# Expert weights cast to bf16 in DRAM ahead of the expert stage, loads guarded by slot, and a combine with more tiles

### What does this kernel compute?

```python
def layer(x):                                   # x: [4, 2048, 2048] f32
    h = layernorm(x)
    Q, K, V = split(h @ W_in.T + b_in)          # W_in [6144, 2048]
    Q, K = rope(Q), rope(K)                     # first 1024 features
    A = sum over tokens of (K / |K|) * V        # one row of 2048 per batch
    x = x + (A * Q) @ W_out.T + b_out + h
    ...
    h = layernorm(x)
    logits = h @ gate_w.T                       # 8 experts
    top_w, top_i = top_k(logits, 2); top_w = softmax(top_w)
    y = sum of the two experts: top_w * (h @ expert_w[e] + expert_b[e])
    return x + y
```

### Which lines change?

While the V and Q weights are loaded (weight tiles 18 to 47), GpSimd also issues 56 DRAM-to-DRAM transfers, each casting half of one expert's weights of one chunk from f32 to bf16 into `e_wb`: experts 4 to 7 of chunk 0, and all experts of chunks 1, 2 and 3. Experts 4 to 7 of chunk 0 are then loaded by ScalarE's queue once the output projection's last group is done; before, GpSimd issued them at that point and between the gathers. Loads of chunks 1 to 4 become indirect: for experts 0 to 5 one is issued at an early slot (2, 5, 8, 11, 14, 17) and one at the old late slot; the index of one of the two is out of bounds, by where the expert's rows end in this routing, and so moves nothing. Chunk 4 is still cast at its load. Eight gathers are issued ahead of the first slot and the rest one per slot. There are four staging tiles, not three, three tiles of `x1` for the combine, not two, and the bias rows are added up to two tiles ahead; the bias row tile is single, not double.

The diff, without the packing of small tiles in SBUF and the semaphore lists:

```diff
--- before.py
+++ after.py
@@ -34,8 +34,14 @@
 CO = [0, 416, 832, 1248, 1664]
 NC = len(WC)
 RS = 16 * 416 * 2
-REL = [7, 15, 17, 18, 19, 20, 21, 22]
-NSTG = 3
+EARLY = [2, 5, 8, 11, 14, 17]
+LATE = [7, 15, 17, 18, 19, 20, 21, 22]
+CAST = [(0, e) for e in range(4, NE)] + [(c, e) for c in (1, 2, 3) for e in range(NE)]
+PIECES = [(c, e, h) for c, e in CAST for h in range(2)]
+NSTG = 4
+NXC = 3
+BIAS = [2, 5, 8, 10, 13, 16, 18, 21]
+BIAS_L = [1, 3, 5, 6, 8, 10, 12, 14]
 
 
 KORD = [0, 4, 1, 5, 2, 6, 3, 7, 8, 9, 10, 11, 12, 13, 14, 15]
@@ -77,9 +83,7 @@
         self.b_col = inp("b_col", [128, 48])
         self.b_o = inp("b_o", [1, D])
         self.g_w = inp("g_w", [128, ND * NE])
-        e_wa = inp("e_wa", [4, NE, 128, ND * 416])
-        e_wl = inp("e_wl", [NE, 128, ND * 384])
-        self.e_w = [e_wa[c] for c in range(4)] + [e_wl]
+        self.e_w = [inp(f"e_w{c}", [NE, 128, ND * WC[c]]) for c in range(NC)]
         self.e_b = inp("e_b", [NE, D])
         self.y = nc.dram_tensor("y", [TO, D], F32, kind="ExternalOutput").ap()
 
...
@@ -122,40 +126,35 @@
         E = B + 200 * K
         self.oh = sb("oh", [128, 2 * NTO, 128], BF16, E)
         self.stg = [sb(f"stg{i}", [128, 416], F32, E + 1664 * i) for i in range(NSTG)]
-        E += 1664 * NSTG
-        self.xc = [sb(f"xc{i}", [128, 416], F32, E + 1664 * i) for i in range(2)]
-        self.y0 = sb("y0", [128, 416], F32, E + 1664 * 2)
-        self.y1 = sb("y1", [128, 416], F32, E + 1664 * 3)
+        Z = E + 1664 * NSTG
+        self.xc = [sb(f"xc{i}", [128, 416], F32, Z + 1664 * i) for i in range(NXC)]
...
 
         self.x1d = nc.dram_tensor("x1d", [TO, D], F32).ap()
         self.x2d = nc.dram_tensor("x2d", [TO, D], BF16).ap()
         self.yd = [nc.dram_tensor(f"yd{c}", [2 * TO, WC[c]], F32).ap() for c in range(NC)]
+        self.e_wb = [nc.dram_tensor(f"e_wb{c}", [NE, 128, ND * WC[c]], BF16).ap() for c in range(4)]
...
@@ -218,6 +224,10 @@
 
     def ps_tr(self, i):
         return self.ptr[i][:, :].bitcast(BF16)
+
+    def landed(self, c, e):
+
+        return 16 * (5 + (1 if e < 4 else 0) + c * (2 if e < len(EARLY) else 1))
 
     def bank_free(self, te, G):
 
@@ -397,9 +407,12 @@
             W = WC[c]
             G = G_E + c * NS + j
             ps = self.ps[G % NB]
-            e = 7 if j == 8 else j
             if j < 7 or j == 8:
-                te.wait_ge(self.d_w[buf(e)], 16 * (6 + c))
+                e = 7 if j == 8 else j
+                if c == 0 and e >= 4:
+                    te.wait_ge(self.d_first[e], 16)
+                else:
+                    te.wait_ge(self.d_w[buf(e)], self.landed(c, e))
             if c == 0:
                 te.wait_ge(S("trea"), j + 1)
                 te.wait_ge(S("treb"), j + 1)
@@ -421,11 +434,11 @@
             if m == 0:
                 te.wait_ge(S("gT"), 1)
             if t == 0:
-                te.wait_ge(self.d_eb[c % 2], 16 * (c // 2 + 1))
+                te.wait_ge(self.d_eb, 16 * (c + 1))
             if m >= 3:
                 te.wait_ge(S("bmr"), m - 2)
             bank = (self.psm, self.ptr[0], self.ptr[1])[m % 3]
-            te.matmul(bank[:, 0:WC[c]], self.gT[:, t, :], self.eb[c % 2][:, 0:WC[c]],
+            te.matmul(bank[:, 0:WC[c]], self.gT[:, t, :], self.eb[:, 0:WC[c]],
                       start=True, stop=True).then_inc(S("bm"), 1)
 
         transpose3(0)
@@ -441,10 +454,12 @@
                         tr = te.transpose(self.psm[:, :].bitcast(BF16)[0:NE, t * 128:(t + 1) * 128],
                                           sm["gbf"][:, t, :], sm["ident"][:, :])
                     tr.then_inc(S("gtr"), 1)
-                if c > 0 and 2 <= j <= 16 and j % 2 == 0:
-                    bias((c - 1) * NTO + (j - 2) // 2)
-        for t in range(NTO):
-            bias((NC - 1) * NTO + t)
+                if 0 < c < NC - 1 and j in BIAS:
+                    bias((c - 1) * NTO + BIAS.index(j))
+                if c == NC - 1 and j in BIAS_L:
+                    bias((c - 1) * NTO + BIAS_L.index(j))
+                if c == NC - 1 and j >= 15:
+                    bias(c * NTO + j - 15)
 
 
     def act(self, s):
...
@@ -589,6 +604,10 @@
             s.activation(out=self.stg[n % NSTG][:, 0:WC[c]], in_=self.ps[G % NB][:, 0:WC[c]],
                          func=AF.Copy).then_inc(S("yev"), 1)
 
+        s.wait_ge(S("mm"), G_E)
+        for e in range(4, NE):
+            s.wait_ge(self.d_pc[e], 32)
+            s.dma_start(out=self.wbuf(buf(e), 0), in_=self.e_wb[0][e]).then_inc(self.d_first[e], 16)
         s.wait_ge(S("dif"), 1)
         s.activation(out=sm["wgt"][:, :, :], in_=sm["dif"][:, :, :], func=AF.Sigmoid).then_inc(S("wgt"), 1)
         untranspose3(0)
@@ -615,6 +634,10 @@
                         op0=ALU.is_lt)
         v.tensor_scalar(out=sm["low"][:, NE:2 * NE, :], in0=sm["t88"][:, :, :], scalar1=0.0, scalar2=None,
                         op0=ALU.is_le)
+        for e in range(NE):
+            v.memset(sm["early"][:, e:e + 1], float(EARLY[e] + 1 if e < len(EARLY) else 0))
+        v.tensor_scalar(out=sm["wrow"][:, :], in0=sm["iota_e"][:, :], scalar1=128.0, scalar2=sm["iota_p"][:, 0:1],
+                        op0=ALU.mult, op1=ALU.add)
         v.memset(sm["eps"][:, :], LN_EPS)
         v.memset(sm["ones"][:, :], 1.0).then_inc(S("ident"), 1)
 
...
@@ -873,6 +897,13 @@
         v.drain()
         v.tensor_add(out=sm["tab"][:, 0:NS], in0=sm["cj"][:, :], in1=sm["st"][:, :]).then_inc(S("tab"), 1)
         v.tensor_add(out=sm["dst"][:, :], in0=sm["dst0"][:, :], in1=sm["inv"][:, :]).then_inc(S("dst"), 1)
+        v.tensor_tensor(out=sm["skip"][:, 0, :], in0=sm["se"][:, NE:2 * NE], in1=sm["early"][:, :], op=ALU.is_gt)
+        v.tensor_tensor(out=sm["skip"][:, 1, :], in0=sm["se"][:, NE:2 * NE], in1=sm["early"][:, :], op=ALU.is_le)
+        v.drain()
+        for k in range(2):
+            o = v.scalar_tensor_tensor(out=sm["wid"][:, k, :], in0=sm["skip"][:, k, :], scalar=4096.0,
+                                       in1=sm["wrow"][:, :], op0=ALU.mult, op1=ALU.add)
+        o.then_inc(S("wid"), 1)
 
         v.tensor_sub(out=sm["dif"][:, :, 0:1], in0=sm["top"][:, :, 0:1], in1=sm["top"][:, :, 1:2])
         v.tensor_sub(out=sm["dif"][:, :, 1:2], in0=sm["top"][:, :, 1:2],
@@ -897,16 +928,20 @@
                               in_=self.psm[:, :].bitcast(BF16)[0:NE, :].rearrange("p (a b) -> p a b", a=8)
                               ).then_inc(S("gT"), 1)
 
-        def combine(m):
-
-            c, t = m // NTO, m % NTO
-            W = WC[c]
+        def add_bias_rows(m):
+
+            W = WC[m // NTO]
             bank = (self.psm, self.ptr[0], self.ptr[1])[m % 3]
-            xc = self.xc[m % 2]
-            v.wait_ge(self.d_xc[m % 2], 16 * (m // 2 + 1))
+            xc = self.xc[m % NXC]
+            v.wait_ge(self.d_xc[m % NXC], 16 * (m // NXC + 1))
             v.wait_ge(S("bm"), m + 1)
             v.scalar_tensor_tensor(out=xc[:, 0:W], in0=bank[:, 0:W], scalar=1.0, in1=xc[:, 0:W],
                                    op0=ALU.mult, op1=ALU.add).then_inc(S("bmr"), 1)
+
+        def combine(m):
+            c, t = m // NTO, m % NTO
+            W = WC[c]
+            xc = self.xc[m % NXC]
             v.wait_ge(self.d_yl, 32 * (m + 1))
             v.drain()
             v.scalar_tensor_tensor(out=xc[:, 0:W], in0=self.y0[:, 0:W], scalar=sm["wgt"][:, t, 0:1],
@@ -915,13 +950,18 @@
             v.scalar_tensor_tensor(out=xc[:, 0:W], in0=self.y1[:, 0:W], scalar=sm["wgt"][:, t, 1:2],
                                    in1=xc[:, 0:W], op0=ALU.mult, op1=ALU.add).then_inc(S("cmb"), 1)
 
-        for m in range((NC - 1) * NTO):
-            combine(m)
+        for c in range(NC - 1):
+            add_bias_rows(c * NTO)
+            add_bias_rows(c * NTO + 1)
+            for t in range(NTO):
+                combine(c * NTO + t)
+                if t + 2 < NTO:
+                    add_bias_rows(c * NTO + t + 2)
         W = WC[NC - 1]
+        v.wait_ge(self.d_fx, 16 * NTO)
         for t in range(NTO):
             m = (NC - 1) * NTO + t
             bank = (self.psm, self.ptr[0], self.ptr[1])[m % 3]
-            v.wait_ge(self.d_fx[t], 16)
             v.wait_ge(S("bm"), m + 1)
             v.scalar_tensor_tensor(out=self.fin[t][0][:, :], in0=bank[:, 0:W], scalar=1.0,
                                    in1=self.fin[t][0][:, :], op0=ALU.mult, op1=ALU.add).then_inc(S("bmr"), 1)
@@ -957,6 +997,14 @@
             if seq < 32:
                 return G_V + (seq - 16) * 4 + 4
             return G_Q + (seq - 32) * 2 + 2
+
+        left = list(PIECES)
+
+        def piece():
+            c, e, h = left.pop(0)
+            n = ND * WC[c] // 2
+            g.dma_start(out=self.e_wb[c][e, :, h * n:(h + 1) * n],
+                        in_=self.e_w[c][e, :, h * n:(h + 1) * n]).then_inc(self.d_pc[e], 16)
 
         for seq in range(48):
             if seq < 3:
@@ -975,6 +1023,10 @@
             if seq == NR - 1:
                 g.dma_start(out=sm["gw"][:, :, :].rearrange("p a b -> p (a b)"),
```

(183 more changed lines are left out.)

### What did one profiled run look like?

The page is one execution under the profiler, slowest core; times in us unless marked ns, Lnnn a source line. Parts: engine busy times, 40 slices in busy tenths (PEclk is TensorE's granted clock), DMA queues, the critical chain, the costliest instruction groups (busy, mean ns, idle before and its releaser), DMA issues.

```text
span 1472.0 us, 17689 instructions; the slowest of 8 cores (1445.7 to 1472.0 us)
## 1 busy us (share of the span) xinstructions
PE 1129.1 (77%) x5880; PEld 555.2 (38%) x5880; DVE 429.0 (29%) x912; ACT 296.9 (20%) x361; POOL 194.8 (13%) x248
## 2 busy tenths in 40 slices
PE   2898999999999999966992709957835684585493
PEld 1444444444444444423441406623412342242251
DVE  4555223355444442023664101101100100120134
ACT  4566144400000022213432103301100100110010
POOL 2000100000000000000001502312210321221131
PEclk9999999999999999987996759989976896797696
DMA  9933712236256180098425994697799899879967
GB/s 240 245 121 112 115 34 39 44 86 98 35 98 97 34 141 15 10 214 245 175 94 137 220 228 97 127 173 184 173 176 177 188 179 174 197 177 181 198 188 226
DMA packets 55121, 209.39 MB, mean 142 GB/s; under 512 B 9111, under 2 KB 29751, under 8 KB 45184
## 3 DMA queue, kind: packets, MB, share of 16 engines
q0 software_dynamic: 24224, 129.60, 47.2%
q1 hardware_dynamic: 30816, 78.68, 17.5%
HBM read 271.21 MB, written 45.09 MB: 215 GB/s over the span
## 4 chain that ended last, share of the span: by engine, by line
PE 46%; DMA 37%; DVE 5%; issue 4%; another core or an unknown queue 3%; ACT 2%; DVEq 2%; SPq 2%; POOL 0%; ACTq 0%; POOLq 0%
PE ps L264 36%; DMA yd<-stg,dst 12%; DMA y<-xc 12%; DMA y<-yd 5%; PE ps L414 4%; PE ps L312 3%; DMA x<-x_all 3%; DMA xs<-x_all 3%; PE ptr L391 1%; SPq L1114 1%; DVE bn L746 1%; DVEq L753 1%; DMA xg<-x2d,idx 1%; DVE xc L915 1%
## 5 line engine op out<-in xcount | busy, mean ns | idle before, releaser
L264 PE MATMUL ps<-xlnT,wr 128*128 128x512 bf16 x2560 | 560.3, 381 | 14.2 <-ACT xlnT L471 14.2
L414 PE MATMUL ps<-ring,xg 128*128 x1840 | 384.4, 373 | 126.6 <-DMA ring<-e_wa 90.2
L264 PEld LDWEIGHTS ps<-xlnT,wr 128*128 128x128 bf16 x2560 | 251.0, 98 | 318.7 <-issue 23.3
L414 PEld LDWEIGHTS ps<-ring,xg 128*128 128x128 bf16 x1840 | 192.8, 106 | 305.6 <-issue 198.0
L1021 POOL DMA_INDIRECT yd<-stg,dst x115 | 116.6, 1014 | 476.5 <-ACT stg L589 467.5
L589 ACT ACTIVATE stg<-ps 128x416 f32<-128x416 f32 (+1 forms) x115 | 58.5, 513 | 550.4 <-DMA yd<-stg,dst 400.7
L312 PE MATMUL ps<-wo,yT 128*128 128x512 bf16 x512 | 117.7, 388 | 7.7 <-DVE x L739 6.3
L685 DVE SCALAR_TENSOR_TENSOR pb<-ps,bcol,kT 128x512 bf16<-128x512 f32 x64 | 48.0, 751 | 110.6 <-PE ps L264 110.6
L912 DVE SCALAR_TENSOR_TENSOR xc<-y,wgt,xc 128x416 f32<-128x416 f32 x32 | 20.9, 652 | 189.7 <-DMA y<-yd 189.7
L312 PEld LDWEIGHTS ps<-wo,yT 128*128 128x128 bf16 x512 | 49.8, 100 | 67.1 <-issue 13.8
L391 PE MATMUL ptr<-ident,xg 128*128 128x128 bf16 x368 | 26.9, 231 | 56.8 <-ACT xg L580 43.9
(11 more groups left out here) (145 smaller groups left out, 548.2 us busy)
## 6 DMA issues: line engine op xcount, KB each, us to landing
ring<-e_wa POOLq DMA_DIRECT2D x32, 1664.0 KB, 30.6
xs<-x_all SPq DMA_DIRECT2D x16, 1024.0 KB, 8.8
y<-yd SPq DMA_DIRECT2D x64, 208.0 KB
ring<-e_wl POOLq DMA_DIRECT2D x8, 1536.0 KB, 29.1
wr<-w_k POOLq DMA_DIRECT2D x16, 512.0 KB, 14.8
wr<-w_v POOLq DMA_DIRECT2D x16, 512.0 KB, 6.2
wo<-w_o POOLq DMA_DIRECT2D x4, 2048.0 KB, 20.0
wr<-w_q POOLq DMA_DIRECT2D x16, 512.0 KB, 6.9
```

The lines of the kernel that those rows point to most:

```text
L264: mm = te.matmul(ps[:, :], self.wr[seq % NR][:, dc, :], xh[:, dc, lo:lo + CH], start=(dc == 0), stop=(dc == ND - 1))
L414: mm = te.matmul(ps[:, 0:W], self.xg[j][:, dc * 128:(dc + 1) * 128], self.ring[:, bass.ds(v - self.RB, W * 2)].bitcast(BF16), start=(dc == ...
```

### What were the times without the change?

| | before |
|---|---|
| median of 3 runs | 1488.74 us |
| profiled execution, its own time | 1474.18 us |
| span of its slowest core | 1472.0 us |
| spans of the 8 cores | 1445.7 to 1472.0 us |
| PE busy | 1129.1 us (77%) |
| VectorE, ScalarE, GpSimd busy | 429.0, 296.9, 194.8 us |
| mean granted TensorE clock of the core | 0.889 |
| chain that ended last | PE 46%, DMA 37%, VectorE 5% |
| software DMA queue | 129.60 MB, 47.2% of 16 engines' span |
| hardware DMA queue | 78.68 MB, 17.5% |
| idle time of PE before the expert matmuls | 126.6 us, 90.2 of it put down to the weight loads |

### Did it help?

Run time went up by 1.4%.

The kernel takes 1512.22 us, the median of 4 runs (1505.49 to 1549.36), against 1487.97 us before: ratio 1.0143 with a 95% interval of 1.0098 to 1.0188. One of the four, 1549.36 us, ran at a lower granted clock on one die and is left out of the ratio. The prediction had 1375 us, faster.

A forecast was written before the change was run, and what follows sets the result against it. TensorE was taken to bound V and Q, DMA the expert stage. Terms of -97 -35 -15 +5 +20 us gave about -120, adjusted for overlap and faster plain rows to 1375 us, range 1315 to 1445; slower had 0.05.

The forecast's parts named there:

- That DMA is idle in V and Q and binds in the expert stage: V and Q: matmuls fill TensorE, DMA 25 to 49% busy; expert stage, 1200 to 1300 us: DMA 93%, TensorE 53 us.
- The price of a piece: V and Q stages: each of 56 pieces costs 5.2 us, about 290 us of DMA work between 180 and 600 us.
- That reading and writing DRAM on eight cores at once may cost more: V and Q stages: DRAM read and written at once on eight cores may cost more, taken as 20 us of stall.
- That ten weight buffers with over 100 us of lead would absorb the backlog: V and Q stages: 445 us of work in 420, but ten buffers hold over 100 us of lead, so TensorE hardly waits.
- The gain of the expert stage: Expert stage: 97 us from bf16 reads, 35 from early first weights, 15 from spread traffic, 5 given back.
- the reading of bf16: Expert stage: 28 loads at about 6.9 us, not 10.4, save about 97 us, perhaps 140 if long rows copy faster.
- The earlier loads, the first weights ahead of the gathers and the rest: Expert stage: first weights save about 35 us of a 44 us wait, early loads 15; skipped loads and issues give 5 back.
- The way to the other side: V and Q stages: pieces of 9 us or more need over 500 us, starve TensorE by about 150; time near 1500 us.

### Why was the prediction wrong?

The main cause of the slower time is that the 56 DRAM-to-DRAM casts, issued during the V and Q stages, need more DRAM bandwidth than these stages leave over, in the queue that also brings the V and Q weights. The last V/Q matmul moved from 621.6 to 793.0 us, +171 us, and that outweighs the 130 us that the expert stage gained; the kernel took 1512.22 us where 1375 were forecast. With the 56 transfers taken out and bf16 weights given, V/Q ended at 618.6 us and the kernel took 1343.92 us, 0.911 of the time before.

**That DMA is idle in V and Q and binds in the expert stage: right.** Before the change its share was 0.25 to 0.49 in V and Q, and 0.93 in a stretch of the expert stage where TensorE worked 53 us of 100.

**The price of a piece (one of the 56 transfers), 5.2 us, taken from casting loads to SBUF: wrong, and the step that failed.** The prediction divided the time of casting loads by the bytes they wrote, 6.1 us per MB, and priced a transfer of 0.85 MB from DRAM to DRAM with it. Those loads only read DRAM, at about 326 GB/s while the queue is busy. A piece reads the same bytes and also writes half as many back to the same DRAM, 2.56 MB of traffic where a load of that size has 1.70. With all cores at work the changed kernel moved 326 GB/s read and written together in the stretch 400 to 500 us (an estimate, from 12.26 MB written of which two thirds are pieces), so a piece costs 7.8 us. When the 56 transfers only copied bf16, with half the read, the queue wrote 16.66 MB in 100 us in place of 12.26, again at 335 GB/s of traffic, and V/Q ended 20.6 us later than before the change. The prediction set the work of the pieces and the 155 us of DMA time busy already against the 420 us from 180 to 600 us, and found 445. With 56 x 7.8 = 437 us it is 592 us: 172 us over, where 171 were measured and 20 forecast. That the two agree to 1 us is luck, as 155 and 420 are rounded; that they are of one size is not, since for the copies, at 5.2 us each, the same sum is 26 us over.

**That reading and writing DRAM on eight cores at once may cost more, taken as 20 us of stall: the right worry, at about an eighth of what came, and not a matter of eight cores.** The same program on one core moved 20.23 MB in that stretch (530 to 540 GB/s of traffic, by an estimate) and had no stall, V/Q ending at 609.9 us; on cores 0 and 1 it moved 12.59 MB, like all eight (12.26), and stalled to 782.5 us. It is the neighbour core that shares the bandwidth: the other six take next to nothing more. The Trainium skill, in HBM Reference under Specifications (TRN2), says that the two cores of a pair share one memory domain of about 716 GB/s, some 358 GB/s each with both streaming; the 326 to 338 GB/s per core here agree with it to 9%, once the bytes read and the bytes written are added, and the 530 to 540 GB/s of one core alone stay below the domain's figure. They are above the 425 GB/s or so that the same section has for a core streaming alone; of the bytes moved here, those read are 405 GB/s, and the sum is what this kernel measured.

**That ten weight buffers with over 100 us of lead would absorb the backlog: wrong in kind.** The stretch that the sum had counted already ended with the stage, so the lead was counted twice. The lead moved the first wait to 526 us, with the queue full from 200 us, but it did not shorten the stage. The last Q weights stand behind nearly every piece, and the stage can't end before they land. Q tiles landed 156.4 us after issue. Even at the price forecast, in the run with copies, V/Q ended 20.6 us late. Lead absorbs a backlog only if the queue clears it before the stage ends, as with only 24 of the 56 casts issued: DMA share 0.61 in the last 100 us, V/Q end at 622.4 us, and 0.966 of the time before.

**What the waits cost beside their length: left out.** Of the 171 us, 138 are more idle time of TensorE and 30 are slower matmuls (590.1 us busy in place of 560.3), at a granted clock of 0.71 to 0.78 in the stretches with waits, where it had been 1.00.

**The gain of the expert stage, 142 us in sum: right in sum, and wrong in its parts.** From the first expert matmul to the last it went from 629.3 to 499.2 us, and with router and tail the gain is 132 us. But the reading of bf16 was put at 97 us, 3.5 us a load, and measured 129 us, 4.6 a load, between a kernel without the casts that was given bf16 weights and one that cast at every load: the row of plain copies that it was priced by had packets of 1.5 KB (10458 for 15.48 MB) against 5.3 KB in the casting loads, while halving 3.41 MB to 1.70 MB at 330 GB/s gives 5.2 us. The earlier loads, the first weights ahead of the gathers and the rest were put at 45 us; alone, without bf16 reads, they gave a ratio of 1.000 (0.9967 to 1.0032) to the kernel before. That the sum came out near 142 is two errors that cancel.

**The way to the other side was named with its mechanism:** a piece of 9 us or more, weights starved by about 150 us, a time near 1500 us. All slower times together were given 0.05. Had the write been added to the read, at the rate of the casting loads, the rows would have given 7.8 us a piece and ranked it first; that a write counts like a read no row had shown.

### What carries over to other kernels?

Price a DRAM-to-DRAM transfer by bytes read plus bytes written, at the rate that a core has while its neighbour works too; a read rate from loads to SBUF leaves out the write. Before filling an idle stretch of DMA with work, add up everything that its queue must move before the stretch's last weights, and stop where that sum meets the stretch's length: with 24 of the 56 pieces V and Q lost nothing and the kernel gained 3.4%; with all 56 it lost 1.4%, where the same loads without any piece, given bf16 weights, gained 8.9%. Buffers ahead put off the first wait and don't raise the capacity.

### What did the runs show of the hardware?

A DMA share of 1.00 doesn't say what limits the DMA: at the same share the engines of one core wrote 20.23 MB in 100 us alone, 12.59 MB with one neighbour, and 12.26 MB with seven others. The six cores further off take 3%, the one neighbour 38% (one execution each of the runs with one and two cores). Bytes read from and bytes written to DRAM drew on one rate: with the neighbour at work it was 326 to 338 GB/s, by an estimate, with nothing, a fifth, a quarter or a third of it written. Whether one core alone, at 530 to 540 GB/s of traffic read and written, is held by its own engines or by the memory was not tested.
